# Reordering the joining half of a delta-rule layer on all engines

## The edit

The order of instructions changes on four engines; of the arithmetic nothing does.

- VectorE: the sums of squares of k and q (`kq_sums`) of the first pair of tiles come ahead of the last convolution, those of the second pair right behind it. `scales` comes after 3 filter taps of this stretch instead of 11 and ahead of `o_norm(e, 1)`. The taps are cut 4, 3, 8, 10 instead of 4, 5, 6, 4, 6.
- GpSimd: both norm powers (`kq_pow`) come ahead of `o_pow(e, 1)`. The power for the routing norm and the one for the next row's layer norm leave the joining half and stand inside `solve`, at its steps 8 and 10.
- ScalarE: the first pair of scaled blocks comes ahead of the u and w copies, the second pair ahead of the w transposes and of the second pair of output copies.
- TensorE: the second pair of Gram blocks for Y comes ahead of the output path, that for `loc` follows the first pair of output matmuls.

```diff
--- before.py
+++ after.py
@@ -574,24 +574,23 @@
                     mix_sum(e, 2)
                     mix_sum(e, 3)
                 if b is not None:
+                    kq_sums(b, 0)
                     conv(b, 5)
-                    kq_sums(b, 0)
+                    kq_sums(b, 1)
                 if e is not None:
                     o_norm(e, 0)
                     o_sums(e, 1)
-                if b is not None:
-                    kq_sums(b, 1)
-                rest_of(5)
+                rest_of(3)
+                if b is not None:
+                    scales(b)
                 if e is not None:
                     o_norm(e, 1)
-                rest_of(6)
-                if b is not None:
-                    scales(b)
+                if b is not None:
                     masked_loc(b, 0)
-                rest_of(4)
+                rest_of(8)
                 if e is not None:
                     add_out(e, 0)
-                rest_of(6)
+                rest_of(10)
                 if e is not None:
                     add_out(e, 1)
                     route_stats(e)
@@ -675,7 +674,11 @@
                 pool.tensor_tensor(rs[b % 2][:, 2 * p:2 * p + 2, :], ss[:, 16 * p:16 * p + 16].rearrange("p (t h) -> p t h", t=2),
                                    mhalf[:, 0:16].rearrange("p (t h) -> p t h", t=2), ALU.pow).then_inc(rs_ready, 1)
 
-            def solve(b):
+            def route_pow(e):
+                pool.wait_ge(g_mean_ready, e * MERGE + MERGE)
+                pool.tensor_tensor(g_rstd[:], g_var[:, 0, :], mhalf[:, 0:NT], ALU.pow).then_inc(g_rstd_ready, 1)
+
+            def solve(b, e):
 
 
                 n = b * NSOLVE
@@ -687,6 +690,10 @@
                     pool.memset(spare[64 * half:64 * half + 64, half:512:34], 1.0).then_inc(solved, 1)
                 pool.wait_ge(Yp_in, b * 32 + 32)
                 for k in range(31):
+                    if k == 8 and e is not None:
+                        route_pow(e)
+                    if k == 10 and b + 1 < B:
+                        norm_pow(b + 1)
                     c, r = k // 2 + 1, 31 - k
                     m = prod[:, 0:c * r].rearrange("p (c i) -> p c i", c=c)
                     pool.wait_ge(solved, n + 3 + 2 * k)
@@ -717,21 +724,18 @@
                     mixb_of(e, 3)
                 if b is not None:
                     conv(b, 4)
-                if e is not None:
-                    o_pow(e, 1)
                 if b is not None:
                     kq_pow(b, 0)
                     kq_pow(b, 1)
                 if e is not None:
-                    pool.wait_ge(g_mean_ready, e * MERGE + MERGE)
-                    pool.tensor_tensor(g_rstd[:], g_var[:, 0, :], mhalf[:, 0:NT], ALU.pow).then_inc(g_rstd_ready, 1)
-                if b is not None and b + 1 < B:
-                    norm_pow(b + 1)
+                    o_pow(e, 1)
 
             def main(b, d, e, nxt):
                 if b is not None:
-                    solve(b)
+                    solve(b, e)
                     vk_of(b)
+                elif e is not None:
+                    route_pow(e)
 
             norm_pow(0)
             stages(join, main)
@@ -877,6 +881,9 @@
                 if b is not None:
                     v_out(b, 0, e)
                     v_out(b, 1, e)
+                if b is not None:
+                    scaled_Y(b, 0)
+                    scaled_Y(b, 1)
                 if d is not None:
                     uw_out(d, 0)
                     uw_out(d, 1)
@@ -884,17 +891,14 @@
                     oT_out(e, 0)
                     oT_out(e, 1)
                 if b is not None:
-                    scaled_Y(b, 0)
-                    scaled_Y(b, 1)
+                    scaled_Y(b, 2)
+                    scaled_Y(b, 3)
                 if d is not None:
                     wT_out(d, 0)
                     wT_out(d, 1)
                 if e is not None:
                     oT_out(e, 2)
                     oT_out(e, 3)
-                if b is not None:
-                    scaled_Y(b, 2)
-                    scaled_Y(b, 3)
                 if d is not None:
                     uw_out(d, 2)
                     uw_out(d, 3)
@@ -1198,6 +1202,8 @@
                 if d is not None:
                     u_w(d, 0)
                     u_w(d, 1)
+                if b is not None:
+                    gram(b, 1, 2)
                 if e is not None:
                     out_T(e, 0, b)
                     out_T(e, 1, b)
@@ -1208,15 +1214,13 @@
                     out_mm(e, 0)
                     out_mm(e, 1)
                 if b is not None:
-                    gram(b, 1, 2)
+                    gram(b, 1, 4)
                 if d is not None:
                     u_w(d, 2)
                     u_w(d, 3)
                 if e is not None:
                     out_T(e, 2, b)
                     out_T(e, 3, b)
-                if b is not None:
-                    gram(b, 1, 4)
                 if e is not None:
                     out_mm(e, 2)
                     out_mm(e, 3)
```

## The program it belongs to

```python
q, k, v = (silu(causal_dwconv(x @ W)) for W in (W_q, W_k, W_v))   # 4 heads of 64
beta = sigmoid(x @ W_b)
q, k = q * rsqrt(sum(q * q) + 1e-6), k * rsqrt(sum(k * k) + 1e-6)
T = inverse of the unit lower triangle with (beta * k) @ k.T below its diagonal
u, w = T @ (beta * v), T @ (beta * k)
delta = scan over chunks of (q, k, u, w)
fir_s, fir_l = causal_dwconv(v, 3 taps), causal_dwconv(v, 31 taps)
hid = gelu(concat(x, fir_s, fir_l, delta) @ W_fuse1 + b_fuse1)
p = gates(hid @ W_fuse2 + b_fuse2)
o = p0 * fir_s + p1 * fir_l + p2 * delta + p3 * v
out = rmsnorm(o) @ W_o
```

## The kernel as it stood

| | before |
|---|---|
| time, median of 3 runs | 1917.98 us (1912.71 to 1931.97) |
| profiled execution, its own time | 1921.95 us |
| its span in the profile | 1920.2 us |
| TensorE busy | 1669.5 us, 87% |
| VectorE busy | 982.6 us, 51% |
| ScalarE busy | 544.6 us, 28% |
| GpSimd busy | 760.9 us, 40% |

### One profiled run, no edit

The page is one execution under the profiler, slowest core; times in us unless marked ns, Lnnn a source line. Parts: engine busy times, 40 slices in busy tenths (PEclk is TensorE's granted clock), DMA queues, the critical chain, the costliest instruction groups (busy, mean ns, idle before and its releaser), DMA issues. The chain is left out here.

```text
span 1920.2 us, 22830 instructions
## 1 busy us (share of the span) xinstructions
PE 1669.5 (87%) x8588; PEld 1118.6 (58%) x8588; DVE 982.6 (51%) x2206; ACT 544.6 (28%) x1180; POOL 760.9 (40%) x948
## 2 busy tenths in 40 slices
PE   4358899898989898879429999999999999999997
PEld 2235566656565656565316667766676556666664
DVE  3538798989888897875461011111013333344422
ACT  3242534334262615232121111111102322222220
POOL 1655657575858576550222334323323111011100
PEclk9669889999989898979659999999999999999999
DMA  3010111111111010101141333323322000000000
GB/s 108 17 23 17 23 28 45 28 45 29 45 28 32 14 50 12 50 12 34 53 158 30 80 86 88 68 37 83 80 37 38 1 22 23 22 23 23 11 7 16
DMA packets 108318, 77.99 MB, mean 41 GB/s; under 512 B 57384, under 2 KB 101424, under 8 KB 108208
## 3 DMA queue, kind: packets, MB, share of 16 engines
q1 hardware_dynamic: 95920, 59.74, 11.0%
q0 software_dynamic: 12288, 16.79, 5.1%
HBM read 51.34 MB, written 25.17 MB: 40 GB/s over the span
## 5 line engine op out<-in xcount | busy, mean ns | idle before, releaser
L383 DVE SCALAR_TENSOR_TENSOR a_firT<-a_v_ch,a_fir_lw,a_firT 128x511 f32<-128x511 f32 (+14 forms) x480 | 342.8, 778 | 0.0
L1521 DVE TENSOR_SCALAR ex_ye<-ps,gT 128x256 f32<-128x256 f32 x64 | 30.9, 484 | 390.1 <-PE ps L1886 390.1
L1886 PE MATMUL ps<-ex_w,ex_mid 128*128 128x256 f32 x1024 | 224.0, 379 | 0.0
L1873 PE MATMUL ps<-ex_gx,ex_w 128*128 128x512 f32 x512 | 222.7, 595 | 0.0
L1886 PEld LDWEIGHTS ps<-ex_w,ex_mid 128*128 128x128 f32 x1024 | 193.9, 190 | 29.8 <-issue 4.3
L1706 POOL DMA_INDIRECT acc_dram<-ex_ye,idxT x64 | 100.2, 1566 | 279.1 <-DVE ex_ye L1521 279.0
L1769 ACT ACTIVATE ex_mid<-ps 128x512 f32<-128x512 f32 x128 | 76.4, 597 | 382.1 <-PE ps L1873 382.1
L1873 PEld LDWEIGHTS ps<-ex_gx,ex_w 128*128 128x128 f32 x512 | 97.6, 191 | 118.8 <-issue 118.4
L693 POOL TENSOR_TENSOR a_prod<-a_Yp,a_spare 128x126 f32<-128x126 f32 (+22 forms) x248 | 153.4, 619 | 25.5 <-DMA a_Yp<-y_dram 5.8
L1087 PE MATMUL ps<-a_firT,a_w_f 128*128 128x512 f32 x256 | 128.7, 626 | 18.8 <-DVE a_firT L383 18.8
L695 POOL TENSOR_TENSOR a_spare<-a_spare,a_prod 128x126 f32<-128x126 f32 (+22 forms) x248 | 132.3, 533 | 19.4
(11 more groups left out here) (275 smaller groups left out, 2947.3 us busy)
## 6 DMA issues: line engine op xcount, KB each, us to landing
ex_w<-in_L_ffn_w SPq DMA_DIRECT2D x16, 1024.0 KB, 8.7
a_xa<-in_L_attn_hidden_states SPq DMA_DIRECT2D x8, 512.0 KB, 4.1
a_xr<-in_L_attn_hidden_states SPq DMA_DIRECT2D x8, 512.0 KB, 4.6
a_Yp<-y_dram SPq DMA_DIRECT2D x16, 256.0 KB, 3.8
acc_dram<-a_xr SPq DMA_DIRECT2D x8, 512.0 KB, 4.4
xn_dram<-a_gxn SPq DMA_DIRECT2D x8, 512.0 KB, 3.1
l_xw<-acc_dram SPq DMA_DIRECT2D x8, 512.0 KB, 3.9
out<-l_xw SPq DMA_DIRECT2D x8, 512.0 KB, 2.9
```

What stands on the lines that cost most here:

```text
L383: nc.vector.scalar_tensor_tensor(out[:, kind, c, s:], v, w[:, c, n - 1 - s:n - s], out[:, kind, c, s:], ALU.mult, ALU.add).then_inc(fir_st ...
L1873: ins = mm(ps[:, up_bank(e, half, f), :], w1[j][:, c, f * P:(f + 1) * P], gx[j][:, c, half * 512:(half + 1) * 512], start=c == 0, stop=c = ...
L1886: ins = mm(dn_slot(n), mid[half][:, f, (n % 4) * CAP:(n % 4 + 1) * CAP], w2[j][:, f, :], start=f == 0, stop=f == FB - 1)
```

## Expected

Two almost level loops were taken to bound the kernel: VectorE's taps and sums, and the solve's own loop. Gains of 3, 4, 9 and 5 us sum to 21 us, giving 1897 us, range 1882 to 1916.

## Timing with the edit

The edit saved 0.59% of the run time.

The changed kernel takes 1907.48 us (median of 7 runs, 1905.22 to 1908.02), the kernel before 1917.98 us beside it. The ratio is 0.9941 with a 95% interval of 0.9922 to 0.9961: 0.6% faster, half of the 21 us that were forecast. The profiled execution's span is 1905.7 us, 14.5 us under that of before, whose profiled execution lay above its median.

What follows compares the result with a forecast made beforehand.

Steps and rivals of the forecast that it cites:

- Y and the powers come earlier: Ahead of the solve: norm powers about 6 us and the last block of Y about 8 us earlier in the new order.
- The two powers inside the solve give 2 us back, so T comes 6 us earlier: In GpSimd's solve: two short powers of about 1 us each give back 2 us, so T comes about 6 us earlier.
- 3 us in the first row, 4 in the second, 5 at the end: At the layer's ends: about 3 and 4 us from two solve-bound rows, about 5 of TensorE's 7.42 us wait for the last T.
- 1.5 us in each of six middle periods, 9 us: In the middle rows: the earlier T is worth 1.5 us a period, 9 us over six, with VectorE then setting the pace.
- VectorE then sets the pace: In the six middle periods: VectorE's stream of taps and sums becomes the limit, so only 1.5 us a period is won.
- The way to end slower: VectorE waits for the second output power, 2 us a period: Second output power behind both norm powers: in-order VectorE waits, 2 us a period, about 1930 us; chance 0.05 of over 1% slower.

## Review

### Why the prediction was half right

The main cause of the measured 0.6%: the gain lies at the two ends of the layer's pipeline, where engines wait for a solve, and the five middle rows give nothing that stands clear of the noise. With the new order in the first two rows and the last alone the kernel took 0.9932 of the time before (0.9905 to 0.9958); with it in the five middle rows alone 0.9991 (0.9972 to 1.0009). The middle gives nothing because the earlier solve takes away TensorE's short wait for T, the solved blocks, and at the same time moves its heavy steps beside 23 filter taps that VectorE must finish before the period can end: they rose from 16.8 to 19.0 us. With the solve's steps cut to one column in these rows, which leaves most of its work out, the taps fell to 15.1 us, the period from 102.8 to about 100 and the kernel to 1890.31 us.

Point by point:

- *Y and the powers come earlier.* Right. Powers 6 us, the last block of Y 8 us earlier were forecast; against the start of the gates the second norm power ends at 36.6 us instead of 43.1, and Y is whole 9.0 us earlier.
- *The two powers inside the solve give 2 us back, so T comes 6 us earlier.* Wrong in size: the powers run 1.0 and 1.4 us, but the whole solve, them included, takes 40.2 us against 41.0, because its steps run shorter: their two rows of the page fall from 285.7 to 262.2 us together. Against the gates it starts 9.3 us earlier and ends 10 us earlier.
- *3 us in the first row, 4 in the second, 5 at the end.* Right in size, a little low: the lead at the block inversion, which needs T, is 7.6 us by row 2, and 8.2 us more come at the last, whose wait of 7.42 us is gone. In the first row the way there was in part another, and that is luck: the first solve starts only 1.2 us earlier, and 3.1 of the 4.2 us of lead are there because it is itself shorter, 34.8 us where it was 37.9. No run tests why.
- *1.5 us in each of six middle periods, 9 us.* This is the term that failed: four whole middle periods take 412.9 us, 412.0 before. Its mechanism was half there. The wait for T did go, and the stretch that holds it became shorter by 3.0 us in four periods, half of the 6 that were forecast for them; 2.5 of these lie in the one period in which a wait of 1.41 us was followed by slow projection matmuls, 5.40 us for eight instead of 3.70. With the two powers put back ahead of the solve, waits of 0.5 to 1.2 us returned in four rows, the slow matmuls in three of them, and periods reached 106 us. What the forecast left out is that VectorE, which it named as the pace, is itself slowed by GpSimd, whose work was moved. It counted the solve's 2 us of powers and not the solve's effect on the taps, 2.2 us a period.
- *VectorE then sets the pace.* Right only for part of the period. From the last scan tap to the next logits TensorE sets it, 22.2 us. The next row's first taps lie beside that stretch: moving the products behind the solve away from ten of them brought these from 9.52 to 6.66 us, and the kernel took 1907.72 us, as without.
- *The way to end slower: VectorE waits for the second output power, 2 us a period.* The wait came, 1.23 us at the output norm, and was made good elsewhere: the joining stretch is 59.3 us, 59.5 before.

What remains open: TensorE's stretch from the last scan tap to the next logits is 23.9 us in some periods, at a mean granted clock of 0.93, and 22.2 in others, at 1.00. Of the four middle periods the short one stands in three of the changed kernel and in one of the kernel before, and these 3.4 us cover a part of what the taps lost. With a late solve in the middle rows the short one stood in 4 of 15 middle periods, in three kernels; with an early one in 19 of 25, in five. That hints at a tie with the solve, but no run here sets where the clock dips.

### What to carry to other kernels

A kernel with a pipeline has ends as well as a middle: price a shorter latency apart for the fill, the steady rows and the drain, and test it by giving rows different orders. Before moving work to an earlier time on an engine that is off the path, look at what will then run beside it; here GpSimd's work, wanted or not, slowed VectorE's taps. And cut a period into the stretches in which one engine after the other ends last, since the same instruction costs in one stretch and is free in the next.

### What the runs showed of the hardware

A tap reads two tensors in SBUF. With GpSimd idle ten took 6.53 us, beside the eight value and key products 9.52, beside the solve's middle steps five took 4.29. The products suffered too: 1.05 us each where they took 0.61 with VectorE at small work. Convolution steps of the same form, whose first input is in PSUM, took 2.30 us for three beside GpSimd's additions and 2.31 with GpSimd idle.

This agrees with the Trainium skill, page "SBUF — State Buffer", section "Who interferes with whom", which says that a VectorE instruction with two SBUF inputs contends with a GpSimd instruction that reads SBUF, and one with a single SBUF input does not, unless it runs in a 2-port mode. The same page of the Trainium skill, section "SBUF: two separate sides", also says that the one that comes second is blocked for the whole instruction of the other. The sizes here are smaller, and the measurement decides: a tap and a product alone would take 0.65 and 0.61 us one behind the other, 1.26 us, and pairs passed at about 1.0 us, so they overlap in part.

TensorE's clock fell behind some short waits and not behind others. With the two powers put back ahead of the solve, TensorE waited 0.62 us for T in one row; over the next 5.3 us the granted clock was 0.68 of 2.4 GHz, a mean between its two levels of 1.2 and 2.4 GHz, and eight matmuls took 5.40 us instead of 3.70. In the kernel before, waits of 0.53, 0.72 and 1.04 us at the same place were followed by these matmuls in 3.70 us at 1.00, and one of 1.41 us by 5.40 us at 0.68. So the length of the wait alone does not decide it.
